# Broadcasting routing weights to 128 partitions with one DMA per expert pair

**Trace summary.** How to read it: one execution, slowest core, us unless ns; L and a number is a source line. 1 busy time by engine, 2 the same in 40 slices (tenths; PEclk the granted TensorE clock), 3 DMA queues, 4 the chain that set the end, 5 groups by cost and what they waited for, 6 DMA issues and landing times.

```text
span 376.4 us, 9489 instructions
## 1 busy us (share of the span) xinstructions
PE 353.0 (94%) x3208; PEld 167.2 (44%) x3208; DVE 306.0 (81%) x644; ACT 260.1 (69%) x368; POOL 270.2 (72%) x277
## 2 busy tenths in 40 slices
PE   6587699899999999999999999999999999999986
PEld 6476343444444443535344444435354444433334
DVE  2267969998989989898989899898989787968544
ACT  2345878766888868687868888687868685858640
POOL 5678349787878798897878787988876557472722
PEclk9999999999999999999999999999999999999999
DMA  3995045080918273553709091644738091929192
GB/s 66 144 227 111 2 99 131 20 208 6 225 32 207 50 166 86 123 131 75 179 29 224 5 214 38 163 90 91 166 75 182 5 235 21 223 73 214 26 229 57
DMA packets 44445, 43.74 MB, mean 116 GB/s; under 512 B 32128, under 2 KB 36224, under 8 KB 44416
## 3 DMA queue, kind: packets, MB, share of 16 engines
q1 hardware_dynamic: 43232, 43.08, 51.9%
q10 hardware_dynamic: 1184, 0.30, 0.3%
HBM read 38.64 MB, written 4.72 MB: 115 GB/s over the span
## 4 chain that ended last, share of the span: by engine, by line
PE 71%; DVE 10%; DMA 7%; issue 5%; SPq 5%; POOL 1%; ACT 1%; DVEq 0%; POOLq 0%; ACTq 0%
PE ps_y L934 27%; PE ps_h L934 26%; PE za L934 9%; DMA resid<-in_x 4%; DMA cw_all<-cw_rows 2%; DVE gy L766 2%; PE zb L1028 2%; PE za L986 2%; SPq L242 2%; PE zb L986 1%; PE zb L992 1%; PE zb L934 1%; DVE probs_t L705 1%; DVE top_ranks L654 1%; DVE acc L766 1%
## 5 line engine op out<-in xcount | busy, mean ns | idle before, releaser
L441 ACT ACTIVATE h<-ps_h,b_col 128x1024 f32<-128x1024 f32 x128 | 137.3, 1112 | 79.5 <-PE ps_h L934 79.2
L360 POOL TENSOR_TENSOR acc<-acc,gy 128x512 f32<-128x512 f32 x93 | 116.9, 1279 | 52.3 <-DVE gy L766 52.3
L934 PE MATMUL ps_h<-x2t,w_sb 64*128 64x512 f32 x512 | 128.0, 616 | 1.7 <-ACT h L441 1.7
L934 PE MATMUL ps_y<-h,w_sb 128*64 128x512 f32 x504 | 121.8, 603 | 1.5 <-DVE acc L766 1.0
L766 DVE SCALAR_TENSOR_TENSOR gy<-ps_y,b_col,cw_all 128x1024 f32<-128x1024 f32 x47 | 59.7, 1270 | 24.5 <-PE ps_y L934 24.0
L934 PEld LDWEIGHTS ps_h<-x2t,w_sb 64*128 64x128 f32 x512 | 43.8, 186 | 73.2 <-issue 54.1
L321 POOL TENSOR_TENSOR rstd<-s_sq,minus_half 128x8 f32<-128x8 f32 x32 | 52.7, 1648 | 19.5 <-DVE s_sq L575 19.5
L934 PEld LDWEIGHTS ps_y<-h,w_sb 128*64 128x64 f32 x504 | 31.5, 136 | 52.2 <-issue 46.9
L314 POOL TENSOR_TENSOR xc<-resid,mean 128x512 f32<-128x512 f32 x32 | 33.6, 1049 | 4.9 <-POOL mean L310 3.6
L570 DVE TENSOR_REDUCE s_sum<-resid 128x8 f32<-128x512 f32 (+1 forms) x32 | 21.8, 680 | 14.6 <-DMA resid<-in_x 8.4
L705 DVE STREAM_TRANSPOSE probs_t<-probs 32x256 f32<-32x256 f32 x64 | 27.8, 434 | 0.8
(11 more groups left out here) (94 smaller groups left out, 462.2 us busy)
## 6 DMA issues: line engine op xcount, KB each, us to landing
cw_all<-cw_rows SPq DMA_DIRECT2D x128, 256.0 KB, 5.8
out<-resid SPq DMA_DIRECT2D x15, 256.0 KB, 7.1
cw_rows<-cw_t SPq DMA_DIRECT2D x64, 8.0 KB, 1.4
w_sb<-in_L_ffn_W SPq DMA_DIRECT2D x3, 256.0 KB
resid<-in_x SPq DMA_DIRECT2D x1, 512.0 KB, 6.9
resid<-in_x SPq DMA_DIRECT2D x1, 256.0 KB, 4.2
resid<-in_x ACTq DMA_DIRECT2D x1, 256.0 KB, 4.6
out<-resid SPq DMA_DIRECT2D x2, 128.0 KB, 2.0
```

The source lines that it names most:

```text
L360: pool.tensor_tensor(acc[img.par][:, at], acc[img.par][:, at], gy[:, pair % 2, at], ALU.add)\
L441: nc.scalar.activation(h[:, slot, :], ps_h[:, slot % 2, :], ACT.Gelu, bias=b1_col[:, e:e + 1])\
L934: return nc.tensor.matmul(*args, start=True, stop=True)
```

**Timings so far.**

- Median of 3 runs: 380.44 us (380.15 to 381.51)
- Profiled execution: its own time: 378.17 us
- Profiled execution: span: 376.4 us
- TensorE matmul busy: 353.0 us (94%)
- VectorE busy: 306.0 us (81%)
- DMA queue q1 (all loads and stores by the program): 43.08 MB, 51.9% of 16 engines
- Loads `cw_all<-cw_rows`: 128 of 256 KB, 5.8 us to landing
- Chain that ended last: PE 71%, DVE 10%, DMA 7%, issue 5%, SyncE queue 5%

**Computes.**

```python
logits = xf @ gate_w + gate_b
probs = softmax(logits)
top2_vals, top2_idx = top_k(probs, 2)
cw = zeros((N, 8)).at[arange(N)[:, None], top2_idx].add(top2_vals)   # routing weights
def step(acc, (w1, bb1, w2, bb2, we)):                               # over the 8 experts
    y = gelu(xf @ w1 + bb1) @ w2 + bb2
    return acc + we[:, None] * y
```

**Modification.** Each expert pair's two loads, one to partitions 0 to 63 and one to partitions 64 to 127, become one load whose source pattern has two levels: two rows of `cw_rows`, four rows apart, each repeated 64 times. The semaphore of a pair now rises by 16 per image in place of 32.

```diff
                     for pair in range(EPAIRS):
-                        for half in range(2):
-                            sp.dma_start(cw_all[b.par][half * CH:(half + 1) * CH, pair, :],
-                                         cw_dram[b.m, half * EPAIRS + pair, :].unsqueeze(0).to_broadcast([CH, TOKENS]))\
-                              .then_inc(cw_loaded[b.par][pair], 16)
+                        sp.dma_start(cw_all[b.par][:, pair, :],
+                                     cw_dram[b.m, :, :].rearrange("(h k) n -> k h n", h=2)[pair].unsqueeze(1)
+                                     .to_broadcast([2, CH, TOKENS])).then_inc(cw_loaded[b.par][pair], 16)
@@ last_pair_weighted and weighted
-                wait(dve, cw_loaded[img.par][pair], 32 * (img.half + 1))
+                wait(dve, cw_loaded[img.par][pair], 16 * (img.half + 1))
```

**Effect.** New time over old: 2.036, so slower.

The changed kernel takes 773.73 us (773.29 to 774.86, six runs) against 380.34 us for the kernel before in the same comparison: 2.036 times as long, 95% interval 2.030 to 2.042. It is slower by 393 us, and the prediction, 379.9 us with a range of 378.4 to 382.0 us, is wrong.

A forecast was written before the change was run, and what follows sets the result against it. TensorE was taken to bound the steady middle, with weight broadcasts running beside it. A typical saving of 0.5 us at the two exposed loads gave 380.44 - 0.5 = 379.9 us, range 378.4 to 382.0 us.

The forecast's parts named there:

- 512 KB take about 2.3 us however they are asked for: At the exposed weight loads: DMA engines already move 229 GB/s at share 1.04, limiting savings to 0 to 1.2 us.
- The slower way: Weight broadcasts spread badly over the DMA engines, say at half rate: about 406 us; slower by over 0.5% had chance 0.16.
- late landings: At half rate, pair-0 weights take 2.3 us longer: about 1.5 us lost on 14 images, 2.3 us at two exposed loads.
- The part on issue slots: Four of eight load issues per image go away; nothing gained for middle images, where SyncE has idle time anyway.
- pair 0 lands by 201.9 us "at the latest": In one image, the first expert pair's weights land by about 201.9, before VectorE's first use at 202.54.
- The two waits that a load ended: VectorE's waits near start and end, 5.6 us in all: 0 to 0.6 us saved at each, second half issued sooner.

**Why the prediction was wrong.**

**The main cause.** The merged load's source pattern has two rows at its outermost level and the 64 copies of each inside. A load so written runs on two of the sixteen DMA engines: while the loads run, the DMA share is 0.13 at 53 GB/s, where the loads before ran at a share of 1.04 and 229 GB/s. One 512 KB load takes 10.2 us, an image's four take about 41 us, and with about 4 us from the last of them until the next image's loads flow, the image's period is 44.5 us in place of 20.25. The same load with only the order of its two levels swapped, 64 copies outside and two rows inside, took 378.37 us; the kernel before, with nothing merged but its 64 copies written as 2 times 32, took 796.78 us. With four steps outermost in the merged load it was 474.25 us at a share of 0.26, with eight 397.16 us at 0.50. The queue's packet counts (41312, 41440, 41696 and 42208 with 2, 4, 8 and 64 steps) differ by just what one small packet for each load and engine gives with 2, 4, 8 and 16 engines.

The Trainium skill's page "DMA: Bandwidth & Descriptors", section "Why a DMA increments its semaphore by 16 and not by 1", says that the number of engines is the largest up to 16 that divides the sizes of the slowest level above size one in both patterns, the source's and the destination's. The trace agrees at 2, 4 and 8 steps by shares of 0.13, 0.26 and 0.50, and at 64 and 128 steps by shares of 1.0.

**The step that failed.** The prediction held that 512 KB take about 2.3 us however they are asked for, since the engines moved 229 GB/s at full share before. How they were asked for decided it: 10.2 us at 53 GB/s. That rate belonged to loads with 64 steps outermost and was carried over to a pattern with two.

**The slower way was named, and sized wrongly.** The prediction did name a two-level pattern spread badly over the engines, at an assumed half rate and with about 406 us, and gave a slower outcome a chance of 0.16. The mechanism was this one; the size was off, since two of sixteen engines is an eighth of them and the rate fell to less than a quarter (53 GB/s of 229). The number 2 stood in the diff, as the first size of the broadcast shape. It also added up late landings image by image, as if each were a shift of its own. At 41 us of loads in a period of 20.25 us the loads can't be late by a fixed amount: they become the period. About half the rate was measured too: with eight steps outermost (121 to 125 GB/s) the kernel took 397.16 us and an image 21.2 us, less than the 406 us added up for it.

**The part on issue slots.** That four of eight issues per image don't matter in the middle, since weights landed ahead of use, holds up: with the levels swapped the four issues of an image took 2.92 us where eight took 5.09, and the kernel gained only 0.4% (ratio 0.996, interval 0.9937 to 0.9983). That pair 0 lands by 201.9 us "at the latest" did not follow from a median landing of 5.8 us, as the longest took 7.8 us; that VectorE waited only twice in 16 images carries the step. The two waits that a load ended (0.7 us near the start, 4.9 us near the end) were forecast to shrink by at most 0.6 us each. The swapped form shows none at all; the load that repeats one row 128 times in one level (378.67 us) still shows one of 3.8 us. The swapped form's loads run at 332 to 336 GB/s in two stretches of 2 us where the two loads to 64 partitions ran at 214 to 246 at the same share, and over the whole span the queue's packets took 39.1% of the engines' time in place of 51.9%. The forecast took a share of 1.04 for the highest rate there is, and it was not. The Trainium skill's page "SBUF — State Buffer", section "Door 1: The DMA port swizzle", gives partitions 0 to 63 half as many ports as 0 to 127 and about 218 GB/s at most; the runs agree that loads to 128 partitions are faster, but 229 GB/s, with loads to both halves in turn on one queue, lies above that figure, and the measurement decides.

**What was not the cause.** TensorE ran at a granted clock of 0.788 on average, and its matmuls of the experts' second product (`ps_y`) took 976 ns in place of 603. From 320 to 322 us the granted clock is 0.50, the 1.2 GHz level, after TensorE had stood idle for 5.8 us, and at 326 us it is back at 1.00 (2.4 GHz). The lower clock goes with the waits and does not set the time: TensorE has 1% of the chain that ended last, and with the levels swapped the clock is 0.993. SyncE's queue has 38% of that chain, but its long issues (9.7 us for the median output store, 17.0 us for the longest) come with the loads on two engines; with the levels swapped the same stores issue in 0.38 to 1.40 us.

**What to carry to other kernels.**

Before two transfers are merged, read the first size of both patterns of the merged one: here a 2 in that place put the load on two of sixteen engines, and repeats written outside the rows put it on all of them. That swap is no ready repair, as it alternates the two experts' weights by partition; no run here merged a pair with every weight in its place and the load on all engines. In the profile, a DMA share of one eighth that holds steady while the chain is DMA and the issuing queue (54% and 38% here) is the sign of it; times sixteen, 0.13 gives the two engines. A rate read from the trace holds for the pattern that it was measured on, and even a share near 1.0 doesn't say that the bytes move as fast as they could: 229 GB/s and 332 to 336 GB/s both stood beside it.

**What was not expected of the hardware.**

- Two and four engines move 26 GB/s each (53 and 106 GB/s), but eight, with eight rows repeated 16 times each, only 15 GB/s each (121 to 125 GB/s at a share of 0.50). What slows them stays open.
- One load to all 128 partitions runs at 326 to 359 GB/s at a share of about 1.0 (in stretches of 2 us), two loads to 64 partitions each at 214 to 246 GB/s at the same share.
- Long issues come with loads that take long to drain: with two engines SyncE spent up to 17.1 us in one load's issue, at most 1.4 us in the kernel before and 2.3 us with the levels swapped.
- The queue's packet count goes with the number of engines that serve a load: one small packet for each load and engine accounts to the packet for the differences between the changed kernel (41312), the kernel before (43232) and the one with the levels swapped (42208).
